# Learning rates applied by GpSimd to the loaded key and value rows instead of by VectorE to the products

### Which function is being tuned?

```python
def step(carry, inp):
    w0_, w1_, w2_ = carry
    qi, ki, vi, lr0i, lr1i, lr2i = inp
    gate = ki @ w0_
    hb = ki @ w2_
    sg = silu(gate)
    hidden = sg * hb
    dhidden = vi @ w1_.transpose(0, 2, 1)
    dhbm = dhidden * sg
    dgba = silu_backprop(dhidden * hb, gate)
    w1g = newtonschulz5(jnp.einsum('bch,bcd->bhd', hidden * lr1i, vi))
    w0g = newtonschulz5(jnp.einsum('bcd,bch->bdh', ki * lr0i, dgba))
    w2g = newtonschulz5(jnp.einsum('bcd,bch->bdh', ki * lr2i, dhbm))
    # w0_, w1_, w2_: gradient added, columns scaled back to their first norms
    oi = silu(qi @ w0_) * (qi @ w2_) @ w1_
    return ((w0_, w1_, w2_), oi)
```

### Which lines change?

A new stage `rate` on GpSimd multiplies the landed rows: the key by the third rate into a new tile `klr2`, then, in place, the key by the first rate and the value by the second. The gradient matmuls read these, and wait for them at `grads_0`. VectorE's three scaled multiplies, each one instruction per head, become plain ones of both heads. `rate` of half x stands in GpSimd's list a half step behind the landing of its rows.

```diff
 POOL_ORDER = (
-    ("row_root", 0, 1, 1), ("root", 1, 1), ("root_x", 1, 3), ("count", 1, 4), ...
+    ("row_root", 0, 1, 1), ("root", 1, 1), ("root_x", 1, 3), ("rate", 0, 0), ("count", 1, 4), ...
 ...
-    ("row_root", 1, 1, 1), ("root", 0, 0), ("root_x", 0, 2), ("count", 0, 3), ...
+    ("row_root", 1, 1, 1), ("root", 0, 0), ("root_x", 0, 2), ("rate", 1, 0), ("count", 0, 3), ...
 ...
+        klr2 = sb("klr2", [P, 2, D])
 ...
+        rated = sig("rated", 2)
 ...
             def grad(x, m, b2, h):
-                lhsT, rhs = {W1: (hid[rows, x, cols], vv), W2: (kk, dhb[rows, x, cols]), W0: (kk, dg[rows, x, cols])}[m]
+                lhsT, rhs = {W1: (hid[rows, x, cols], vv), W2: (klr2[rows, x, cols], dhb[rows, x, cols]),
+                             W0: (kk, dg[rows, x, cols])}[m]
             def grads_0(x, it):
+                pe.wait_ge(rated[x].sem, rated[x].at(it, 2))
                 pe.wait_ge(dgd[x].sem, dgd[x].at(it, 1))
 ...
             def both(x, it):
-                v.wait_ge(k_in[x].sem, k_in[x].at(it, 8))
                 v.wait_ge(td[x].sem, td[x].at(it, 1))
                 v.wait_ge(u2d[x].sem, u2d[x].at(it, 1))
-                scaled(pp, x, prod[:, x, W2, 0:D], 0, us).then_inc(ppd[x].sem, 1)
+                v.tensor_tensor(pp[:, x, :], prod[:, x, W2, 0:D], us[:, x, :], ALU.mult).then_inc(ppd[x].sem, 1)
             def token_dhb(x, it):
-                v.wait_ge(k_in[x].sem, k_in[x].at(it, 8))
 ...
-                scaled(dhb, x, prod[:, x, W2, 0:D], 2, sg).then_inc(dhbd[x].sem, 1)
+                v.tensor_tensor(dhb[:, x, :], prod[:, x, W2, 0:D], sg[:, x, :], ALU.mult).then_inc(dhbd[x].sem, 1)
             def token_hid(x, it):
-                v.wait_ge(k_in[x].sem, k_in[x].at(it, 8))
 ...
-                scaled(hid, x, prod[:, x, W1, 0:D], 1, sg).then_inc(hidd[x].sem, 1)
+                v.tensor_tensor(hid[:, x, :], prod[:, x, W1, 0:D], sg[:, x, :], ALU.mult).then_inc(hidd[x].sem, 1)
 ...
             pool.tensor_tensor(wn0[:, :], wss[:, 0, :], half[:, :], ALU.pow).then_inc(initn, 1)
 
+            def rate(x, it):
+                pool.wait_ge(k_in[x].sem, k_in[x].at(it, 8))
+                if it:
+                    pool.wait_ge(gps[x].sem, gps[x].at(it - 1, LOTS))
+
+                def by_head(a, lo, n):
+                    return a[:, x, lo * HD:(lo + n) * HD].rearrange("p (j d) -> p j d", d=HD)
+
+                def rates(lo, n):
+                    return lr[:, x, lo:lo + n].unsqueeze(2).broadcast_to([P, n, HD])
+
+                pool.tensor_tensor(by_head(klr2, 0, H), by_head(kv, 0, H), rates(2 * H, H), ALU.mult).then_inc(rated[x].sem, 1)
+                pool.wait_ge(rated[x].sem, rated[x].at(it, 1))
+                pool.tensor_tensor(by_head(kv, 0, 2 * H), by_head(kv, 0, 2 * H), rates(0, 2 * H), ALU.mult).then_inc(rated[x].sem, 1)
```

More of the change, by code:

```diff
@@ L524 @@
 POOL_ORDER = (
-    ("row_root", 0, 1, 1), ("root", 1, 1), ("root_x", 1, 3), ("count", 1, 4), ("row_root", 0, 1, 2), ("send", 0, 0, 0),
+    ("row_root", 0, 1, 1), ("root", 1, 1), ("root_x", 1, 3), ("rate", 0, 0), ("count", 1, 4), ("row_root", 0, 1, 2), ("send", 0, 0, 0),
     ("renorm", 0, 1), ("aim", 1, 4), ("send", 0, 0, 1), ("row_root", 1, 1, 0), ("root_o", 1, 2), ("send", 0, 0, 2),
-    ("row_root", 1, 1, 1), ("root", 0, 0), ("root_x", 0, 2), ("count", 0, 3), ("row_root", 1, 1, 2), ("send", 1, 0, 0),
+    ("row_root", 1, 1, 1), ("root", 0, 0), ("root_x", 0, 2), ("rate", 1, 0), ("count", 0, 3), ("row_root", 1, 1, 2), ("send", 1, 0, 0),
     ("renorm", 1, 1), ("aim", 0, 3), ("send", 1, 0, 1), ("row_root", 0, 0, 0), ("root_o", 0, 1), ("send", 1, 0, 2),
@@ L1114, in first_tables @@
                 v.tensor_scalar(code[:, :, 7], code[:, :, 7], later[:, 0:1], None, ALU.add).then_inc(w_scaled, 1)
[L1116 to L1123, removed]
             def gate(x, it):
@@ L1394, in _ @@
             in_order(POOL_ORDER, {
-                "root_o": root_o, "root_x": root_x, "count": count, "aim": aim, "send": send, "root": root, "row_root": row_root, "renorm": renorm})
+                "rate": rate, "root_o": root_o, "root_x": root_x, "count": count, "aim": aim, "send": send, "root": root, "row_root": row_root, "renorm": renorm})
     return rows_out
```

### What did one profiled run look like?

The page is one execution under the profiler, slowest core; times in us unless marked ns, Lnnn a source line. Parts: engine busy times, 40 slices in busy tenths (PEclk is TensorE's granted clock), DMA queues, the critical chain, the costliest instruction groups (busy, mean ns, idle before and its releaser), DMA issues. The chain is left out here.

```text
span 1626.7 us, 44227 instructions
## 1 busy us (share of the span) xinstructions
PE 1492.5 (92%) x12543; PEld 990.9 (61%) x12543; DVE 1257.1 (77%) x4395; ACT 1007.1 (62%) x2284; POOL 817.6 (50%) x932
## 2 busy tenths in 40 slices
PE   7995899999999999999985399999999999999996
PEld 4664677777777777777764255555555555555774
DVE  5663778888888888888885588777777777774998
ACT  4773577776677777667762266666766766763221
POOL 1333233677777677767777434334434434433333
PEclk9997899999999999999995699999999999999998
DMA  3875354444555552323322576767776676633995
GB/s 119 260 233 165 127 157 131 152 145 151 176 166 163 167 151 86 87 82 95 95 83 96 157 195 198 214 194 200 202 206 200 198 209 195 204 88 82 267 264 138
DMA packets 264980, 264.38 MB, mean 163 GB/s; under 512 B 87467, under 2 KB 236313, under 8 KB 264752
## 3 DMA queue, kind: packets, MB, share of 16 engines
q1 hardware_dynamic: 204464, 176.51, 37.7%
q10 hardware_dynamic: 40320, 33.96, 8.6%
q0 software_dynamic: 19968, 51.16, 8.6%
HBM read 142.70 MB, written 122.98 MB: 163 GB/s over the span
## 5 line engine op out<-in xcount | busy, mean ns | idle before, releaser
L1741 POOL DMA_INDIRECT scratch_y<-eo,goes x224 | 225.6, 1007 | 340.7 <-ACT eo L1835 290.6
L1766 PE MATMUL e_psGU<-wexp,e_xT 128*64 x896 | 290.8, 467 | 0.2 <-issue 0.2
L1768 PE MATMUL e_psGU<-e_up,e_xT 128*64 128x352 f32 x896 | 290.8, 467 | 0.0
L1373 POOL DMA_INDIRECT scratch_buf<-rows,dest x180 | 187.9, 1044 | 47.8 <-issue 38.8
L1383 POOL TENSOR_TENSOR f_wnr<-f_wss,f_half 128x4 f32<-128x4 f32 x96 | 108.9, 1134 | 172.0 <-DVE f_wss L1201 171.2
L1856 ACT ACTIVATE e_up<-wexp 128x704 f32 x224 | 177.0, 790 | 26.3 <-issue 26.3
L1766 PEld LDWEIGHTS e_psGU<-wexp,e_xT 128*64 128x64 f32 x896 | 113.8, 137 | 122.2 <-issue 122.2
L1976 DVE COPY e_down<-wexp 128x512 f32 x224 | 93.8, 419 | 94.0 <-PE e_psD L1791 93.2
L1835 ACT ACTIVATE eo<-e_psD 128x256 f32<-128x256 f32 x224 | 85.5, 384 | 88.7 <-issue 47.5
L1824 ACT ACTIVATE e_sgm<-e_psGU 128x176 f32<-128x176 f32 x224 | 71.1, 318 | 77.8 <-PE e_psGU L1768 63.9
L1785 PE MATMUL e_psD<-wexp,e_hT 112*64 x448 | 115.8, 380 | 1.6 <-DVE e_hT L1931 1.6
(11 more groups left out here) (338 smaller groups left out, 4384.5 us busy)
## 6 DMA issues: line engine op xcount, KB each, us to landing
e_xg<-scratch_buf ACTq DMA_DIRECT2D x436, 66.0 KB
scratch_y<-f_blank SPq DMA_DIRECT2D x64, 384.0 KB
c_g<-scratch_y SPq DMA_DIRECT2D x64, 384.0 KB, 7.6
scratch_qkvT<-q_tT SPq DMA_DIRECT2D x16, 768.0 KB, 5.1
wexp<-in_wgT SPq DMA_DIRECT2D x64, 176.0 KB, 3.6
wexp<-in_wuT SPq DMA_DIRECT2D x64, 176.0 KB, 3.6
scratch_buf<-f_blank SPq DMA_DIRECT2D x65, 132.0 KB, 1.9
scratch_kv<-q_y SPq DMA_DIRECT2D x16, 512.0 KB, 2.8
```

What stands on the lines that cost most here:

```text
L1373: pool.indirect_dma_start(out=T["buf"], out_offset=bass.IndirectOffsetOnAxis(dest[:, i, k:k + 1], 0), in_=rows[:, i % RR, :], in_offset=No ...
L1741: pool.indirect_dma_start(out=T["y"], out_offset=bass.IndirectOffsetOnAxis(goes[:, n:n + 1], 0), in_=eo[:, n % OB, :], in_offset=None, bou ...
L1766: pe.matmul(psGU[0:RT, n % 2, 0:2 * F], xT[:, n % 4, k, 0:RT], ring[:, bass.ds(at[n] + k * 2 * F, 2 * F)], start=(k == 0), stop=(k == KD - 1))
L1768: mm = pe.matmul(psGU[RT:P, n % 2, 0:2 * F], xT[:, n % 4, k, RT:P], up2[:, n % 2, k * 2 * F:(k + 1) * 2 * F], start=(k == 0), stop=(k == K ...
```

### What were the times without the change?

| what | value |
|---|---|
| time, median of 3 | 1629.54 us (1629.47 to 1631.02) |
| the profiled execution's own time | 1628.81 us |
| its span in the profile | 1626.7 us |
| busy: PE, DVE, ACT, POOL | 1492.5, 1257.1, 1007.1, 817.6 us |
| granted TensorE clock, mean | 0.96 of full speed |
| 300 to 700 us (inside the scan): PE, DVE, ACT, POOL busy | 378.5, 346.2, 286.5, 288.2 of 400 us |

### What was predicted before the run?

The prediction took TensorE to carry the half step of about 21.8 us. It added 8.0 us for the late start and took off 1.0 us for VectorE: 1629.5 + 8.0 - 1.0 = 1636.5 us, range 1630.5 to 1640.5.

### What happened to the run time?

Slower: a run takes 0.85% more time than it did.

| | before | after |
|---|---|---|
| time, median of 8 runs each | 1629.43 us | 1643.67 us |
| ratio, 95% interval | | 1.0085 (1.0074 to 1.0096) |
| the profiled execution's own time, its span | 1628.81, 1626.7 us | 1643.91, 1642.2 us |
| VectorE (DVE) busy, 300 to 700 us | 346.2 us | 336.6 us |
| GpSimd (POOL) busy, 300 to 700 us | 288.2 us | 314.1 us |

The kernel became slower by 0.85%, some 14 us; 1636.5 us was forecast. VectorE does less, GpSimd more, and the steady half step hasn't moved. Nearly the whole difference in the scan arises in its first four half steps: the spacings sum to 82.3 us before and 95.0 us after, 12.7 us more. The other 27 spacings sum to 588.5 and 589.4 us; one to three of them are 22.7 us in place of 21.8 in every profile, that of the kernel before too. The scan's first product started at 149.06 us before and at 150.17 after.

A forecast was written before the change was run, and what follows sets the result against it.

The forecast's parts named there:

- Steady half steps gain nothing from VectorE's saving: Scan over chunks: TensorE carries the half step, so VectorE's saving of about 0.55 us per half step is lost in waits.
- took off 1 us: Scan: VectorE's lighter multiplies save 1 us in all over the 31 later half steps, mostly the unfilled first ones.
- GpSimd's added multiplies cost nothing in the steady part: Steady scan: added multiplies of about 1.03 and 0.5 us fall where GpSimd idles for 3 us, costing nothing.
- The first gradient waits for the initial norms' root: First half step: rates stand behind that root on GpSimd, so the first gradient matmul starts at 161.8, 8.5 us later.
- The forecast's 8.0 us for all behind it: Everything behind the first gradient matmul is shifted by about 8.0 us, once.
- 0.5 us back: First half step: about 0.5 us returns, as VectorE's squares no longer queue behind the initial norms before the row sums.
- The step that failed: GpSimd's added multiplies, about 1.03 and 0.5 us: free in the steady stretch; in the first half step a later start.

### Why the direction was right and the size was wrong

**Main cause.** The changed kernel takes 1643.67 us against 1629.43 us, 14 us more, because its first four half steps grew from 82.3 to 95.0 us. The larger part is one wait: the first gradient matmul stood 9.65 us for GpSimd, whose rate multiplies stood behind the root of the initial norms. With the first rate stage moved ahead of that root the kernel took 1633.45 us, against 1630.6 us for the kernel before on that chip (ratio 1.0025). The smaller part is a collision of GpSimd's multiplies with VectorE's small norm operations in those four half steps; with the multiplies held back until these were done, and the wait left in, the kernel took 1638.14 us (ratio 1.0047). With both removed the kernel took 1630.38 us (ratio 1.0008, 0.9997 to 1.0020), the time of before.

**Steady half steps gain nothing from VectorE's saving: right.** The forecast said that the 0.55 us saved by making three pairs of multiplies three single ones would be lost in waits for TensorE. The half step stayed at 21.8 us. Over some 18 half steps (300 to 700 us) VectorE's busy time fell by 9.6 us, and its weight update waited 10.2 us for TensorE's product, where it had stood 2.3 us before. With VectorE's part of the change alone, the rates left out of the computation, the kernel took 1630.50 us (ratio 1.0001). The forecast still took off 1 us, mostly for the unfilled first half steps. No run shows that term: the first four half steps sum to 82.2 us with VectorE's lighter list and no losses, and to 82.3 before.

**GpSimd's added multiplies cost nothing in the steady part: right.** They took 0.62 and 1.04 us, and fell into a wait of GpSimd for VectorE's sums of the weights' squares. From 300 to 700 us that wait shrank from 64.9 to 39.4 us, and the half step stayed at 21.8 us. With only the wait at the start removed, the 27 half steps behind the first four took 588.7 us, against 588.5 before.

**The first gradient waits for the initial norms' root: right, and nearly right in size.** Forecast at 161.8 us, it started at 162.65, in a phase whose first matmul itself began 1.1 us later in that execution (150.17 against 149.06). The start was thus 8.2 us later net of this shift. The forecast's 8.0 us for all behind it held too: with the wait left in and the collision removed, the first four half steps were 7.7 us longer than before, and the kernel 7.5 us (1638.14 against 1630.6). That the sum came out so near is partly luck. The forecast expected 0.5 us back, since VectorE's squares would no longer queue behind the initial norms. They no longer did (L1157 waits for ScalarE now), but the row sums came 6.3 us behind the first gradient, against 5.8 before. TensorE, which had stood for 9.65 us, ran the four first gradient matmuls at 1.2 GHz in 1.22 us; before, it had stood for 1.45 us and ran them at 2.4 GHz in 0.71. In the one profile taken with the wait left in and the collision removed, TensorE's early return to 2.4 GHz made good for it: it came 3.7 us behind the start of the scaling that feeds the first polynomial (`f_A`), against 5.4 to 6.4 us in the profiles of the other kernels.

**The step that failed: GpSimd's added multiplies were put at nothing in every half step, on a reading of the steady part alone.** The forecast said "this costs nothing" of the steady stretch, and its sum holds no term for them in the unfilled first half steps either, beyond the wait at the start. They cost 3.0 us over the first four half steps with the start wait removed (85.2 us against 82.3), and 5.0 us on top of it. What was missed is not whether GpSimd is idle (in the kernel before it stood for 14.75 us behind its first `root`), but what VectorE does meanwhile. In the steady part `root_x` runs between GpSimd's `root` and `rate`, and VectorE's norm operations, which wait for the same `root`, are over before the multiplies start. `root_x` lags by two and three iterations, so in the first four half steps `rate` directly follows `root`, and multiplies and norm operations start within 0.1 us of each other. One operation, 128x12 in bf16, took 0.57 us in place of 0.17, another, 128x12 in f32, 0.82 in place of 0.17, each ending with the GpSimd multiply beside it. A rule of the Trainium skill bears on this: "SBUF — State Buffer", section "Who interferes with whom", has a VectorE instruction with two SBUF inputs, or in a mode that uses both ports, blocked in full while a GpSimd instruction that reads SBUF holds the port pair that they share. By that rule the one-input reciprocal between the two goes free if it is in no such mode; the trace agrees, with 0.23 us in both kernels, and so do the two ends that meet GpSimd's within 0.03 us. The 0.82 us operation reads two SBUF inputs; the 0.57 us one reads a single tensor, so by that rule it would be in such a mode, which no row here shows directly. With the rates held back until the norm operations were done, both took 0.17 us and the kernel 1638.14 us (ratio 1.0047, against 1.0085). The lags of `root` and `root_x`, which let the two meet, stand in the written order of the kernel before.

**The sizes do not simply add.** Against before, the first four half steps were longer by 12.7 us with both losses, by 7.7 us with the start wait alone and by 3.0 us with the collisions alone. The 2.0 us between 10.7 and 12.7 arise in the first two half steps (1.6 and 0.7 us; in the fourth it is 0.3 us the other way). With the wait alone TensorE was back at 2.4 GHz at about 177.3 us, with both losses at about 180.5, and that goes with about 1 us of it. Whether the collision delays that return or the one profile had it early by chance stays open: in the profiles of the other kernels it came neither sooner nor later with the collision than without.

### What carries over to other kernels?

A stage that is moved to another engine also inherits that engine's setup: look for what stands in its program ahead of the ordered work, and whose results that waits for, before saying what the first pass costs. A place that is harmless in the steady part needn't be so while the pipeline fills, as the entries that keep two operations apart there aren't running yet. Go through the written order with the lags applied for each early iteration, and ask which small operations the long one then meets. Work taken from an engine that soon after waits for another one makes that wait longer, and the kernel no shorter: 0.55 us in each of 32 half steps bought nothing here.

### What did the runs show of the hardware that wasn't expected?

Small VectorE operations of 128x12 elements grew from 0.17 us to 0.57 and 0.82 us beside GpSimd multiplies of 0.61 and 1.04 us, and each ended within 0.03 us of one. In the steady part the same multiplies run beside VectorE's 128x512 operation that reads one operand in PSUM and one in SBUF (`f_A`), and its mean is 683 ns in both kernels, so that there it made no difference.

After 9.65 us of idling TensorE ran the four first gradient matmuls in 1.22 us in place of 0.71, at a granted clock of 0.50. Even so the wait did not cost more than itself: with it as the only loss, the matmuls started 8.4 us later behind their input than before, and the first four half steps were 7.7 us longer. Without such a wait, too, the clock fell in the first half step: in the kernel before TensorE ran at 1.2 GHz from about 155.5 to about 169.2 us, by the granted clock in stretches of 2 us.
